# A last projection with longer rings and one Newton iteration for four tiles

**Trace summary.** One profiled execution on the slowest core, in us unless ns is written; L12 is line 12 of the kernel. 1 busy time (PEld: TensorE's weight loads), 2 busy tenths in 40 slices (PEclk: granted clock), 3 DMA queues, 4 the chain that ended last, 5 costly groups with the idle time before them and its releaser, 6 DMA issues.

```text
span 3614.5 us, 78211 instructions; the slowest of 8 cores (3590.6 to 3614.5 us)
## 1 busy us (share of the span) xinstructions
PE 3391.7 (94%) x26276; PEld 2401.0 (66%) x26276; DVE 2115.0 (59%) x5473; ACT 1271.3 (35%) x2370; POOL 633.5 (18%) x485
## 2 busy tenths in 40 slices
PE   2669999999999999999999999999789999999996
PEld 1235677777777777777777777776477777777842
DVE  2435666666666666666666666644455555555267
ACT  1220344343434343434343434333622222222244
POOL 3311121212121212121212121110100000000034
PEclk8889999999999999999999999999899999999998
DMA  9985556565656565665454545421632222322157
GB/s 195 252 220 140 141 135 151 135 151 135 151 135 151 136 153 137 151 136 148 122 135 122 135 127 130 126 95 32 209 96 94 82 72 84 93 84 61 65 199 255
DMA packets 492116, 485.52 MB, mean 134 GB/s; under 512 B 353552, under 2 KB 402704, under 8 KB 488272
## 3 DMA queue, kind: packets, MB, share of 16 engines
q1 hardware_dynamic: 484944, 455.21, 46.2%
q0 software_dynamic: 6656, 25.17, 5.1%
q10 hardware_dynamic: 128, 0.13, 0.0%
HBM read 362.85 MB, written 81.92 MB: 123 GB/s over the span
## 4 chain that ended last, share of the span: by engine, by line
PE 83%; DVE 7%; issue 3%; DMA 2%; SPq 2%; ACT 1%; POOL 1%; DVEq 0%; POOLq 0%; ACTq 0%
PE PB L965 25%; PE PB L953 25%; PE PB L931 7%; PE PA L916 6%; PE PA L1024 5%; PE PA L1008 5%; PE PB L983 3%; PE PB L1024 2%; PE PB L1008 2%; PE PA L1042 2%; SPq L279 2%; DMA lnm<-lnb 1%; DVE ubn L591 1%; DVE ubn L592 1%; SPq L262 1%
## 5 line engine op out<-in xcount | busy, mean ns | idle before, releaser
L842 ACT ACTIVATE ex<-PA 128x1024 bf16<-128x1024 f32 (+15 forms) x1024 | 636.8, 623 | 1263.2 <-PE PA L916 1255.8
L965 PE MATMUL PB<-wb,lnf 128*128 128x256 bf16 x8192 | 1062.7, 273 | 8.6 <-DVE va L684 8.5
L953 PE MATMUL PB<-lnf,wb 128*128 128x512 bf16 x4096 | 1051.5, 379 | 8.0 <-issue 3.7
L965 PEld LDWEIGHTS PB<-wb,lnf 128*128 128x128 bf16 x8192 | 763.6, 98 | 101.5 <-issue 18.7
L684 DVE CAST va<-PB 128x256 bf16<-128x256 f32 x1024 | 434.7, 425 | 498.5 <-PE PB L965 494.3
L506 POOL TENSOR_SCALAR lnb<-xs,nm,rs 128x1024 bf16<-128x1024 f32 x288 | 345.9, 1201 | 1874.5 <-ACT rs L770 1769.0
L953 PEld LDWEIGHTS PB<-lnf,wb 128*128 128x128 bf16 x4096 | 375.0, 97 | 345.7 <-issue 33.1
L931 PEld LDWEIGHTS PB<-ex,va 128*65 128x65 bf16 x4096 | 357.0, 113 | 240.8 <-issue 25.9
L705 DVE TENSOR_TENSOR ex<-ex,mtab 128x64 bf16<-128x64 bf16 x1024 | 385.5, 377 | 189.5 <-ACT ex L842 187.8
L698 DVE CAST kf<-PB 128x512 bf16<-128x512 f32 x512 | 352.5, 689 | 191.9 <-PE PB L953 184.0
L931 PE MATMUL PB<-ex,va 128*65 128x256 bf16 (+15 forms) x4096 | 424.9, 225 | 15.5 <-DVE ex L705 12.1
(11 more groups left out here) (124 smaller groups left out, 3133.7 us busy)
## 6 DMA issues: line engine op xcount, KB each, us to landing
xs<-xg SPq DMA_DIRECT2D x256, 512.0 KB, 4.8
xs<-xm SPq DMA_DIRECT2D x64, 512.0 KB, 5.0
wb<-wkb SPq DMA_DIRECT2D x64, 512.0 KB, 4.1
wb<-wvb SPq DMA_DIRECT2D x64, 512.0 KB, 5.2
x1d<-xs SPq DMA_DIRECT2D x32, 512.0 KB, 2.6
l<-ln SPq DMA_DIRECT2D x32, 512.0 KB, 4.2
x1r<-x1d SPq DMA_DIRECT2D x32, 512.0 KB, 5.9
y<-x1r SPq DMA_DIRECT2D x32, 512.0 KB, 4.1
```

The lines of the kernel that those rows point to most:

```text
L842: sc.activation(sub3(ex[A % NEX], vs, [256, 4], [1, 256 - vs]), sub3(PT[A % 2], vs, [256, 4], [1, 256 - vs]), AF.Exp, scale=1.0 / 64.0).th ...
L953: mm = te.matmul(KP, wb[u % 2][:, 256 * dmc + 128 * hl:256 * dmc + 128 * (hl + 1)], lnf[b % 2][:, 2048 * dmc + 512 * g4:2048 * dmc + 512 * ...
L965: mm = te.matmul(VP, lnf[b % 2][:, 2048 * dmc + 128 * i:2048 * dmc + 128 * (i + 1)], wb[u % 2][:, 2048 + 256 * dmc:2048 + 256 * (dmc + 1)] ...
```

**Timings so far.**

| what | value |
|---|---|
| time, median of 3 runs | 3614.37 us (3613.49 to 3616.2) |
| profiled execution, its own time | 3616.08 us |
| its span on the slowest core | 3614.5 us (fastest core 3590.6) |
| TensorE busy | 3391.7 us, 94% |
| VectorE busy | 2115.0 us, 59% |
| ScalarE busy | 1271.3 us, 35% |
| GpSimd busy | 633.5 us, 18% |
| TensorE waiting for operand loads, 3430 to 3615 us | 8.3 + 3.1 us |
| TensorE waiting for the last gate, 3430 to 3615 us | 0.7 us |

**Computes.**

```python
# x: (16, 2048, 1024) f32
def ffn(x, ...):                      # scan over 16 batches, then:
    c_final, _ = lax.scan(step, c0, x)          # gates: sigmoid, sigmoid, tanh
    h = jnp.tanh(jnp.einsum('tbi,oi->tbo', x, wo) + c_final @ uo.T + bo)
    return h
x = x + layernorm(attention(layernorm(x)))      # causal, 16 heads of 64
x = x + layernorm(ffn(layernorm(x)))            # the change acts on the last line
```

**Patch.** The last projection takes the batches in the order 15, 14, 13, 0 to 12; the first three are still in the ring of three that the gates read. Four more buffers, which attention's output and its transposed tiles had used, make a ring of seven for the operands, and four of them are loaded during the last two steps of the scan. hs and x1r become rings of eight. Newton is done for four tiles at once (two for each of the last two groups) with ten instructions instead of thirteen. The residual is made in two steps: GpSimd adds the shift to x1r (a tensor_scalar), then VectorE computes hs * r + x1r, one group behind the statistics. ScalarE only does the tanh.

```diff
+FORDER = [15, 14, 13] + list(range(13))
+FGROUPS = [(4 * g, 4) for g in range(7)] + [(28, 2), (30, 2)]
...
-    hs = [at(f"hs{i}", 1024, F32, o_lnf1 + 4096 * i) for i in range(4)]
-    x1r = [at(f"x1r{i}", 1024, F32, o_lnf1 + 16384 + 4096 * i) for i in range(4)]
+    cuo = [at(f"cuo{i}", 1024, BF16, o_avs + 2048 * i) for i in range(2)]
+    hs = [at(f"hs{i}", 1024, F32, o_kf + 4096 * i) for i in range(8)]
+    x1r = [at(f"x1r{i}", 1024, F32, o_lnf1 + 4096 * i) for i in range(8)]
+    l2f = [l2[0], l2[2], l2[1]] + lst + oft
...
+            def load_final(k):
+                if k >= 7:
+                    sp.wait_ge(s_wo, 2 * (k - 6))
+                sp.dma_start(out=l2f[k % 7], in_=ln2[FORDER[k]]).then_inc(s_fl[k % 7], 16)
+
+            def load_x1(f):
+                t, st = FORDER[f // 2], f % 2
+                if f >= 8:
+                    sp.wait_ge(s_yst[f % 8], 16 * (f // 8))
+                sp.dma_start(out=x1r[f % 8], in_=x1d[t, 128 * st:128 * (st + 1), :]
+                             ).then_inc(s_x1r[f % 8], 16)
...
             sp.wait_ge(s_gg, NF)
-            for f in range(4):
...
+            for f in range(6):
+                load_x1(f)
             for f in range(NU):
...
+                if f + 6 < NU:
+                    load_x1(f + 6)
+                if st == 1 and f // 2 + 7 < NT:
+                    load_final(f // 2 + 7)
                 sp.wait_ge(s_y, f + 1)
+                sp.dma_start(out=y[t, 128 * st:128 * (st + 1), :], in_=x1r[f % 8]
+                             ).then_inc(s_yst[f % 8], 16)
...
-            for f in range(NU):
-                gp.wait_ge(s_x1r[f % 4], 16 * (f // 4 + 1))
-                gp.wait_ge(s_z, f + 1)
-                gp.tensor_add(x1r[f % 4], x1r[f % 4], hs[f % 4]).then_inc(s_y, 1)
+            for g, (f0, size) in enumerate(FGROUPS):
+                gp.wait_ge(s_frs, g + 1)
+                for k in range(size):
+                    f = f0 + k
+                    gp.wait_ge(s_x1r[f % 8], 16 * (f // 8 + 1))
+                    gp.tensor_scalar(x1r[f % 8], x1r[f % 8], 1.0, unm[g % 2][:, k:k + 1],
+                                     ALU.mult, ALU.add).then_inc(s_xn, 1)
...
-                    chain(ve.tensor_mul(h, v, g))
+                    chain(ve.scalar_tensor_tensor(h, v, -0.5, g, ALU.mult, ALU.mult))
                     chained()
                     chain(ve.tensor_mul(h, h, g))
                     chained()
-                    chain(ve.tensor_scalar(h, h, -0.5, 1.5, ALU.mult, ALU.add))
-                    chained()
-                    chain(ve.tensor_mul(g if it == 0 else r_out, g, h))
+                    chain(ve.scalar_tensor_tensor(g if it == 0 else r_out, h, 1.5, g,
+                                                  ALU.add, ALU.mult))
...
+            def residual(f, g, k):
+                ve.wait_ge(s_xn, f + 1)
+                ve.scalar_tensor_tensor(x1r[f % 8], hs[f % 8], urs[g % 2][:, k:k + 1],
+                                        x1r[f % 8], ALU.mult, ALU.add).then_inc(s_y, 1)
+
+            for g, (f0, size) in enumerate(FGROUPS):
+                p = g % 2
+                for k in range(size):
+                    ve.wait_ge(s_h, f0 + k + 1)
+                    full_stats(hs[(f0 + k) % 8], ubn[k % 2], umv[p][:, 2 * k:2 * k + 2])
+                    if g > 0:
+                        late = FGROUPS[g - 1]
+                        for j in range(k * late[1] // size, (k + 1) * late[1] // size):
+                            residual(late[0] + j, g - 1, j)
...
+                newton(mean, var, p, size, urs[p][:, 0:size], unm[p][:, 0:size], s_frs)
...
-            def scale_h(t):
-                sc.wait_ge(s_frs, t + 1)
...
+            for f in range(NU):
+                sc.wait_ge(s_wo, f + 1)
+                if f >= 8:
+                    sc.wait_ge(s_y, f - 7)
+                sc.activation(hs[f % 8], PT[f % 4], AF.Tanh).then_inc(s_h, 1)
```

More of the change, by code:

```diff
@@ L118, in build_program @@
     qb = [at(f"qb{i}", 1024, BF16) for i in range(2)]
+    o_avs = here()
     avs = at("avs", 1024, F32)
@@ L135, in build_program @@
     incc = at("incc_sb", 8, F32)
-    nw = [[at(f"nw{p}_{i}", 2, F32) for i in range(3)] for p in range(2)]
+    nw = [[at(f"nw{p}_{i}", 4, F32) for i in range(3)] for p in range(2)]
     ubn = [at(f"ubn{i}", 12, F32) for i in range(2)]
-    umv = [at(f"umv{i}", 4, F32) for i in range(2)]
-    urs = [at(f"urs{i}", 2, F32) for i in range(2)]
-    unm = [at(f"unm{i}", 2, F32) for i in range(2)]
+    umv = [at(f"umv{i}", 8, F32) for i in range(2)]
+    urs = [at(f"urs{i}", 4, F32) for i in range(2)]
+    unm = [at(f"unm{i}", 4, F32) for i in range(2)]
     lrs = [at(f"lrs{i}", 2, F32) for i in range(2)]
@@ L170, in build_program @@
     bo_row = at("bo_row", 1024, BF16, o_lnb + 6144)
-    cuo = [at(f"cuo{i}", 1024, BF16, o_kf + 4 * 8192 + 2048 * i) for i in range(2)]
-    hs = [at(f"hs{i}", 1024, F32, o_lnf1 + 4096 * i) for i in range(4)]
-    x1r = [at(f"x1r{i}", 1024, F32, o_lnf1 + 16384 + 4096 * i) for i in range(4)]
+    cuo = [at(f"cuo{i}", 1024, BF16, o_avs + 2048 * i) for i in range(2)]
+    hs = [at(f"hs{i}", 1024, F32, o_kf + 4096 * i) for i in range(8)]
+    x1r = [at(f"x1r{i}", 1024, F32, o_lnf1 + 4096 * i) for i in range(8)]
+    l2f = [l2[0], l2[2], l2[1]] + lst + oft
     with ctx:
@@ L245, in build_program @@
         s_frs = sem("s_frs")
-        s_z = sem("s_z")
-        s_x1r = [sem(f"s_x1r{i}") for i in range(4)]
+        s_fl = [sem(f"s_fl{i}") for i in range(7)]
+        s_xn = sem("s_xn")
+        s_x1r = [sem(f"s_x1r{i}") for i in range(8)]
         s_y = sem("s_y")
-        s_yst = [sem(f"s_yst{i}") for i in range(4)]
+        s_yst = [sem(f"s_yst{i}") for i in range(8)]
         SETUP = 5
@@ L352, in store_l2, with load_l2 @@
                 sp.dma_start(out=ln2[t], in_=lst[t % 2]).then_inc(s_l2st[t % 2], 16)
-            def load_l2(j):
-                t = j % NT
+            def load_l2(t):
                 sp.wait_ge(s_l2st[t % 2], 16 * (t // 2 + 1))
[L357 to L361, removed]
+                if t >= 3:
+                    sp.wait_ge(s_gg, 8 * (t - 2))
+                sp.dma_start(out=l2[t % 3], in_=ln2[t]).then_inc(s_l2l[t % 3], 16)
+            def load_final(k):
[8 more added lines that the diff above has]
+                             ).then_inc(s_x1r[f % 8], 16)
             for z in range(4):
@@ L458, in _ @@
                         load_ffn("wo")
-                        load_l2(NT)
-                    if t == NT - 1 and m == 2:
-                        load_l2(NT + 1)
+                        sp.wait_ge(s_l2st[0], 16 * (NT // 2))
+                        sp.wait_ge(s_l2st[1], 16 * (NT // 2))
+                        for k in range(3, 7):
+                            load_final(k)
             sp.wait_ge(s_gg, NF)
-            for f in range(4):
[L464 to L467, removed]
-            for f in range(NU):
-                t, st = divmod(f, 2)
-                if st == 0 and t + 3 < NT:
-                    load_l2(NT + t + 3)
-                sp.wait_ge(s_y, f + 1)
[L473 to L481, removed]
+            for f in range(6):
+                load_x1(f)
+            for f in range(NU):
+                t, st = FORDER[f // 2], f % 2
+                if f + 6 < NU:
+                    load_x1(f + 6)
+                if st == 1 and f // 2 + 7 < NT:
+                    load_final(f // 2 + 7)
+                sp.wait_ge(s_y, f + 1)
+                sp.dma_start(out=y[t, 128 * st:128 * (st + 1), :], in_=x1r[f % 8]
+                             ).then_inc(s_yst[f % 8], 16)
+            for i in range(8):
+                sp.wait_ge(s_yst[i], 16 * (NU // 8))
         @blk.gpsimd
@@ L598, in newton @@
                 vi, gi = v.bitcast(I32), g.bitcast(I32)
+                if n > 1:
+                    v, g, h, r_out, m_out = (sub3(a, 0, [1, n], [1, 1])
+                                             for a in (v, g, h, r_out, m_out))
                 chained()
@@ L610, in newton @@
                     chained()
-                    chain(ve.tensor_scalar(h, h, -0.5, 1.5, ALU.mult, ALU.add))
-                    chained()
-                    chain(ve.tensor_mul(g if it == 0 else r_out, g, h))
+                    chain(ve.scalar_tensor_tensor(g if it == 0 else r_out, h, 1.5, g,
+                                                  ALU.add, ALU.mult))
                 chained()
-                chain(ve.tensor_mul(h, mean, r_out))
-                chained()
-                ve.tensor_single_scalar(m_out, h, -1.0, ALU.mult).then_inc(done, 1)
+                ve.scalar_tensor_tensor(m_out, mean, -1.0, r_out, ALU.mult,
+                                        ALU.mult).then_inc(done, 1)
             def u_first(w):
@@ L747, in _ @@
                         l2_stats(w)
[L748 to L758, removed]
+            def residual(f, g, k):
[11 more added lines that the diff above has]
+                            residual(late[0] + j, g - 1, j)
```

(13 more changed lines are left out.)

**Forecast.** VectorE was taken to bound the last projection, TensorE afterwards: 25 us off for pace, 2 for the tail, at most 0.7 for the early start, 2 charged for DMA; predicted 3589 us, range 3580 to 3601.

**After the run.** The edit saved 0.93% of the run time.

The changed kernel takes 3581.29 us against 3613.93 us before, a ratio of 0.9907 with a 95% interval of 0.989 to 0.9924: 32.6 us or 0.9% faster.

A forecast was written before the change was run, and what follows sets the result against it.

The forecast's parts named there:

- the change acts on the last projection: Claimed the change acts on the last projection, from about 3437 us to 3614.5 us.
- VectorE, not TensorE, sets the pace of the last stage before: Last projection before: VectorE takes 9.37 us a pair, 4.69 us a tile; TensorE needs only 3.89 us a tile.
- TensorE becomes the limit, 25 us off: Last projection after: TensorE sets the pace, saving 32 x (4.69 - 3.89) = 25 us.
- 2 for the tail: After the last tile: ScalarE's scaling and GpSimd's 2.35 us addition go, saving another 2 us.
- four tiles cost VectorE near 14.5 us: Last projection after: one 2.7 us Newton, four times 1.65 us statistics, four 1.2 us residual operations; 3.6 us a tile.
- GpSimd then works behind a Newton, no longer during one: Last projection after: GpSimd works right behind a Newton, so its 2351 ns addition no longer lies beside a Newton step.
- loads and stores cost 2 us: Last projection: 1.31 MB a tile would need 4.0 us of DMA; early loads give slack, so 2 us is charged.
- the early start is worth at most 0.7 us: Start of the last projection: starting earlier saves at most the 0.7 us that TensorE waited there.

**Why the prediction was right, and where it was not.**

The main cause: VectorE's serial row of small operations got shorter in both places where the end of the kernel hangs on it. In the last stage, where VectorE set the pace, a Newton of ten steps for four tiles, with longer rings and a new residual around it, put VectorE under TensorE's pace, and the stage fell from 177.8 to 154.7 us; with a Newton for every two tiles in the changed kernel it took 164.8 us. In the scan the three steps saved in each single-tile Newton cut the time from 806.2 to 795.8 us. With the long Newton back in the scan alone the kernel took 3593.14 us, the scan 807.2 us, and the last stage stayed at 154.7 us.

The measured 3581.29 us lies at the lower end of the range that had been set down (3580 to 3601, middle 3589). The range held by the mechanism that was named: the last stage alone gave 23.1 us where 25 were forecast, and with the long Newton back in the scan the time is 3593.14 us, near the middle. The third of the gain that came from the scan was not counted at all, and it nearly took the time out of the range.

- **That the change acts on the last projection.** This step was wrong, and it is the main reason why 25 us were forecast and 32.6 measured. The shortened Newton is a helper that the scan calls too, twice for each tile of the attention's output. There VectorE is busy about half the time and looks harmless, but at each of 13 steps between batches TensorE waits for VectorE's last tile of the state, and a Newton stands just before that tile. The wait fell from 16.8 to 6.5 us, 0.79 us a time, which is 3 steps of 0.265 us. The waits of the kernel before show it, 16.7 us in 13 waits in the scan, and the forecast counted those of the last stage alone.
- **That VectorE, not TensorE, sets the pace of the last stage before.** Right. Its pair took 9.37 us against TensorE's 2 x 3.89. With the longer operand ring alone TensorE's 11.4 us of waits for operands disappeared, its last matmul with wo came 11.4 us earlier, the tail behind it grew by 10.5 us, and the stage moved from 177.8 to 176.9 us only.
- **That TensorE becomes the limit, 25 us off.** Right in kind: TensorE runs a tile every 3.89 us without a gap. In size the last matmul with wo came 18.6 us earlier and the tail after it fell from 25.1 to 20.5 us, in sum 23.1 us where 25 for the pace, 2 for the tail and minus 2 for DMA had been set down. For TensorE the pace of 4.69 us had not held for all 32 tiles: on the slowest core before, its first ten came without a wait for an operand. After that it lost 11.4 us to such waits, and some 6 us (an estimate from the matmuls' times) in 26 matmuls that took up to 634 ns in place of 379: behind each of three waits of 2.0 to 3.2 us the granted clock was 0.50, the lower of its two levels, for 3.4 us.
- **That four tiles cost VectorE near 14.5 us.** Right in sum: of the 15.55 us from one Newton's end to the next VectorE waited 0.90 us for a tanh, which leaves 14.65 us for its own row. The terms were off and made up for each other. As set down (a Newton of 2.7 us, four times 1.65 us of statistics, four residual operations of 1.2 us) they add up to 14.1, not 14.5. The Newton took 2.5 us and the statistics of a tile 1.5 (once 1.9), and the residual operation was mis-sized: 1.59 us on average, 1.26 by itself and up to 2.13 beside GpSimd.
- **That GpSimd then works behind a Newton, no longer during one.** Right, and what it gains is the tail rather than the pace. With the residual put back on ScalarE and GpSimd, groups of four kept, TensorE's pace stayed and the last stage took 158.9 us, 4.2 us more. The chain that ended last there has four steps of Newton of 1.0 to 2.2 us in the last two groups, each ending with an addition, and a scaling and an addition behind the last Newton; what each of these costs is not separated.
- **That loads and stores cost 2 us.** They cost nothing that shows: in the changed kernel no TensorE wait in the last stage is for an operand, and all 205.6 us for which GpSimd waited there are for VectorE, none for a residual load, at a DMA share of 0.87 to 0.94 between 3460 and 3560 us.
- **That the early start is worth at most 0.7 us.** It is worth nothing: the 0.7 us are a wait for the last gate and are there after, too.

How the parts add up in the last stage: 177.8 us before; 171.3 with the short Newton alone; 165.8 with the longer rings as well; 158.9 with one Newton for four tiles; 154.7 with the new residual. In pairs the new residual gained 1.0 us (165.8 to 164.8), in fours 4.2. So the parts do not simply add, and the order of this list matters.

The long steps of Newton follow GpSimd. In the kernel before:

```profile
3501.93 4.66 POOL L563 TENSOR_TENSOR x1r<-x1r,hs 128x1024 f32<-128x1024 f32 x2 [3.11 <-ACT hs L891]
3504.42 2.20 DVE L602 TENSOR_SCALAR nw<-nw 128x2 int32<-128x2 int32 x1
```

GpSimd's two additions ended at 3506.59, the Newton step on 128 x 2 elements, begun at 3504.42, at 3506.62, while a bn_stats beside an addition took 0.68 us as ever. On the slowest core all 29 Newton steps of that stage that took more than 0.4 us ended within 0.03 us behind an addition; in the changed kernel, where no GpSimd pass lies beside a Newton there, none took more than 0.18 us. The Trainium skill, page "SBUF — State Buffer", section "SBUF: two separate sides", says that VectorE and GpSimd share one pair of ports as an exclusive lock: a GpSimd operation, or a VectorE operation in a two-port mode or with two inputs in SBUF, whichever starts first, has it for the whole instruction, and the other is blocked. These rows agree that the step waits for the end of GpSimd's instruction; in which mode it ran no run here shows.

**What to carry to other kernels.**

When a helper is made cheaper, list all its callers and read the waits at each: an engine at half load can still hold up another at one point of every step, and 0.8 us there, 13 times, was a third of this gain. A row of tiny dependent operations costs its number of steps and hardly its width, so share it among tiles; but look at the pace behind the deep rings and not at TensorE's busy share, because rings that hold twelve tiles hide a slow engine until the end. Keep GpSimd passes away from a serial row of VectorE, and put them beside operations that they do not delay: here bn_stats kept its 0.68 us beside one, while Newton's steps, with one input or two, and the residual operation did not. No run tried passes beside bn_stats alone.

**What was not expected of the hardware.**

A Newton step takes 0.16 us, and 0.265 us from start to start, whether it works on one, two or four columns. A step of 128 x 2 elements that meets a GpSimd addition of 1024 columns takes up to 2.35 us, and with the sharing by four and the old residual two in succession did, 2.21 and 2.20 us. The 128 x 1024 residual operation on VectorE does not always wait for the whole of GpSimd's burst: within one burst of GpSimd passes it took 2.06 us or 1.7 us, and 1.26 us outside one. The two engines seem to take turns: in the burst from 3470.67 us the second pass ended at 3472.89, the residual operation, begun at 3471.91 beside it, at 3473.96, and the third pass at 3474.94, after 2.08 us where an undisturbed pass took 1.12.
